# Attention: the mixing products of both batch halves issued together in every second step

## What was changed

`mix` now runs only in odd steps, for the first group of a pair, and does the products of both batch halves one behind the other: 32 in the program, 64 matmul instructions. Even steps have no mixing. Each half still raises `mixed` once, and the waits that stood before the first half stand before both. What follows the last step mixes once instead of three times.

```diff
             def mix(i, G):
 
-                bh = G % 2
                 m = i * (GROUPS // 2) + G // 2
                 p = G // NG % 2
                 if G % NG == 0:
                     pe.wait_ge(v_head, 2 * i + G // NG + 1)
-                if bh == 0:
-                    pe.wait_ge(placed_dve, 2 * BY_DVE * (m + 1))
-                    pe.wait_ge(placed_act, 2 * (GRP - BY_DVE) * (m + 1))
-                    if m > 0:
-                        pe.wait_ge(taken, m)
-                    else:
-                        pe.wait_ge(mix_clear, 1)
-                for j in range(JT):
+                pe.wait_ge(placed_dve, 2 * BY_DVE * (m + 1))
+                pe.wait_ge(placed_act, 2 * (GRP - BY_DVE) * (m + 1))
+                if m > 0:
+                    pe.wait_ge(taken, m)
+                else:
+                    pe.wait_ge(mix_clear, 1)
+                for bh in range(2):
+                  for j in range(JT):
                     for c in range(GRP):
                         b = bh * GRP + c
                         last = mm(mixed_ps[32 * c:32 * c + SUMS, bh * P:(bh + 1) * P], vh[:, p, j, b, :],
                                   probT[G // 2 % 2][:, j, :, :].rearrange("p t (w b v) -> p b (t w) v", w=W4, b=NB)[:, b, :, :],
                                   start=(j == 0), stop=(j == JT - 1))
-                last.then_inc(mixed, 1)
+                  last.then_inc(mixed, 1)
...
             def pair(i):
                 for G in range(GROUPS):
                     score(i, G)
-                    if before(i, G - 3):
+                    if G % 2 == 1 and before(i, G - 3):
                         mix(i, G - 3)
                     if before(i, G - 1):
                         turn(i, G - 1)
...
             done = HEADS // 2
-            mix(done, -3)
             turn(done, -1)
             mix(done, -2)
-            mix(done, -1)
```

## What the kernel has to compute

```python
scores = jnp.einsum('bhqd,bhkd->bhqk', q, k) * scale
rel = jnp.einsum('bhqd,hrd->bhqr', q, table)
idx = jnp.arange(s)[:, None] - jnp.arange(s)[None, :] + (s - 1)
rpe_scores = jnp.take_along_axis(rel, jnp.broadcast_to(idx[None, None], (b, H, s, s)), axis=-1)
attn = jax.nn.softmax(scores + rpe_scores, axis=-1)
ctx = jnp.einsum('bhqk,bhkd->bhqd', attn, v)
```

## The kernel as it stood

| | |
|---|---|
| time, median of 3 runs | 1769.18 us (1765.44 to 1771.01) |
| profiled execution, own time | 1774.53 us |
| its span | 1772.8 us |
| TensorE (PE) busy, whole span | 1475.9 us (83%) |
| VectorE (DVE) busy | 1319.8 us (74%) |
| ScalarE (ACT) busy | 931.7 us (53%) |
| GpSimd (POOL) busy | 602.3 us (34%) |

### Its profile

The page is one execution under the profiler, slowest core; times in us unless marked ns, Lnnn a source line. Parts: engine busy times, 40 slices in busy tenths (PEclk is TensorE's granted clock), DMA queues, the critical chain, the costliest instruction groups (busy, mean ns, idle before and its releaser), DMA issues. The chain is left out here.

```text
span 1772.8 us, 41862 instructions
## 1 busy us (share of the span) xinstructions
PE 1475.9 (83%) x15118; PEld 999.0 (56%) x15118; DVE 1319.8 (74%) x3621; ACT 931.7 (53%) x2167; POOL 602.3 (34%) x584
## 2 busy tenths in 40 slices
PE   4277677767699588999999999999999975979990
PEld 2277677667564244555555555555555544657770
DVE  6899999999549844676666666666667658748886
ACT  7555555555120125666666666666666631336660
POOL 0876676663003134211111111111111004373345
PEclk7688887888779799999999999999999986889995
DMA  2400000000000011111111111111111000038962
GB/s 72 137 2 1 1 1 1 1 1 1 13 0 1 18 11 30 31 29 28 32 32 26 26 27 30 31 30 31 31 31 28 5 15 9 17 109 226 242 173 87
DMA packets 150357, 71.54 MB, mean 40 GB/s; under 512 B 95234, under 2 KB 135700, under 8 KB 150164
## 3 DMA queue, kind: packets, MB, share of 16 engines
q1 hardware_dynamic: 145492, 60.62, 15.6%
q0 software_dynamic: 4096, 8.40, 1.6%
q10 hardware_dynamic: 576, 0.07, 0.0%
HBM read 38.11 MB, written 18.35 MB: 32 GB/s over the span
## 5 line engine op out<-in xcount | busy, mean ns | idle before, releaser
L1239 DVE TENSOR_REDUCE ntop<-score 128x1 f32<-128x512 f32 x512 | 318.1, 683 | 253.0 <-PE score L1120 253.0
L1198 ACT ACTIVATE prob<-score,ntop 128x512 f32<-128x512 f32 x512 | 317.7, 688 | 269.6 <-DVE ntop L1239 269.6
L440 ACT ACTIVATE hist<-zp 128x168 f32<-128x168 f32 (+1 forms) x768 | 224.4, 313 | 171.6 <-DVE zp L408 170.9
L1156 PE MATMUL turned<-ident,prob 128*128 128x128 f32 x2048 | 268.5, 280 | 1.4 <-DVE probT L1182 1.4
L490 PEld LDWEIGHTS py<-hist,diagC 128*128 128x128 f32 x2048 | 261.7, 213 | 0.0
L490 PE MATMUL py<-hist,diagC 128*128 128x128 f32 x2048 | 261.4, 296 | 0.0
L1120 PE MATMUL score<-ks,qs 64*128 64x512 f32 x1024 | 257.7, 622 | 0.0
L1156 PEld LDWEIGHTS turned<-ident,prob 128*128 128x128 f32 x2048 | 219.0, 141 | 49.4 <-issue 27.4
L460 POOL TENSOR_TENSOR xb<-xc,Bm 128x1024 f32<-128x1024 f32 x128 | 244.9, 1951 | 1.3
L403 DVE TENSOR_TENSOR gp<-hist,Ap 128x168 f32<-128x168 f32 (+1 forms) x768 | 231.0, 331 | 15.2 <-POOL xb L460 15.2
L408 DVE TENSOR_TENSOR zp<-gp,xb 128x168 f32<-128x168 f32 (+1 forms) x768 | 234.7, 336 | 0.0
(11 more groups left out here) (304 smaller groups left out, 1637.3 us busy)
## 6 DMA issues: line engine op xcount, KB each, us to landing
w<-in_ew SPq DMA_DIRECT2D x46, 320.0 KB, 3.6
tb<-in_table SPq DMA_DIRECT2D x64, 127.1 KB
sorted_h<-nought SPq DMA_DIRECT2D x2, 2944.0 KB, 17.2
xs<-sorted_h SPq DMA_DIRECT2D x46, 128.0 KB
sorted_y<-ysb SPq DMA_DIRECT2D x46, 128.0 KB, 3.4
rel_q<-q_sb SPq DMA_DIRECT2D x256, 8.0 KB
ks<-k_sb SPq DMA_DIRECT2D x32, 128.0 KB
key_q<-q_sb SPq DMA_DIRECT2D x248, 8.0 KB
```

The source lines that it names most:

```text
L440: nc.scalar.activation(hist[:, par, u, lo:hi], zp[j][:, 0:hi - lo], ACT.Tanh)\
L1156: last = nc.tensor.transpose(turned_ps[BANK[e]][:, j * P:(j + 1) * P], prob[G % 2][e][:, j * P:(j + 1) * P], ident[:, :])
L1198: nc.scalar.activation(prob[G % 2][e][:, :], score_ps[r][:, :], ACT.Exp, bias=ntop[:, G % 2, e:e + 1]).then_inc(prob_ready, 1)
L1239: v.tensor_reduce(ntop[:, G % 2, e:e + 1], score_ps[r][:, :], AX.X, ALU.max, negate=True)\
```

## On the chip

Run time went up by 2.9%.

The changed kernel takes 1821.67 us (median of 10 runs, 1815.78 to 1830.95) against 1767.94 us of the kernel before, measured again beside it (10 runs). The ratio is 1.0293, with a 95% interval of 1.0262 to 1.0325: 53.7 us slower.

The account below looks back on a forecast made before the run. The prediction took TensorE to bound attention. Odd steps +1.00 us and even steps -0.06 us made 0.94 us a pair, times 64 = 60 us; 1769.2 + 60 = 1829 us, range 1815 to 1840.

Parts of the forecast that it names:

- TensorE bounds the steps of the kernel before: Attention, two neighbouring steps of 6.01 us: TensorE claimed busy for all 6.01 us, at a granted clock of 1.00.
- the even step would give back 0 to 0.1 us: Even step: loses 1.00 us of mixing but saves only 0 to 0.1 us, its last four transposes waiting for VectorE's copy.
- the copy starts when the maxima end: Even step, kernel before: VectorE's copy starts at 1013.28, when four score maxima end, not when its transposes do.
- the odd step grows by 1.00 us: Odd step: with 64 products before its transposes it waits for nothing new and grows by the whole 1.00 us.
- 0.9 us of idle time in 13 costs no clock: Pair of steps, changed kernel: TensorE idles about 0.9 us in 13, expected too little to cost clock.
- The sum of 60 us: All 64 pairs of attention steps: +1.00 - 0.06 = 0.94 us a pair, 60 us slower in all.
- The way to no change: Even step: last four transposes don't hang on the copy, whole 1.00 us returns, 1768 us; within 0.3% had chance 0.05.

## Afterwards

### Why the prediction was right, and where its terms were off

The measured cause first: in the changed kernel every second step of attention has 5.11 us of work for TensorE and still lasts 6.00 us, since the last four transposes wait 0.89 us for a copy on VectorE that stands behind four maxima of the same step's scores. The other step got that work on top and grew from 6.01 to 6.89 us. A pair of steps went from 12.02 to 12.89 us, and 64 times 0.87 is 56 us, beside 54.0 us more of attention in the two profiles and 53.7 us more in the medians. With nothing but the maxima of those steps cut to half the keys, so that VectorE's row of work ended 0.87 us sooner, the changed kernel took 1767.3 us, as the kernel before does (ratio 0.9987, interval 0.9968 to 1.0006). The same cut in the kernel before changed nothing (0.9983, interval 0.9964 to 1.0003). So it is this row of work on VectorE that kept the even step from getting shorter, and not the joining of 64 products that cost the time.

Point by point:

- That TensorE bounds the steps of the kernel before: right. It is busy for 6.01 of 6.01 us, and halving the maxima on VectorE bought nothing there. The Trainium skill, Perfetto Trace Analysis, section Tensor Engine Instruction (MATMUL, LD_WEIGHTS), says that the end of a TensorE instruction in a profile is estimated from its size, not observed. The lengths of steps are taken from start to start for that reason, and the trace agrees with the page: 16 transposes are shown as 2.10 us, and the next products start 2.02 to 2.03 us after the first of them.
- That the even step would give back 0 to 0.1 us of the 1.00 us taken out, as the last four transposes wait for VectorE's copy: right. It gave back 0.01 us. The estimate had been 0.06 us. It had left out that the transposes restart only 0.06 us after the copy's end (1031.37 to 1031.43), and that from their restart to the next step the last four take 0.59 us (1031.43 to 1032.02), where a quarter of an unbroken row of sixteen is 0.51.
- That in the kernel before the copy starts when the maxima end, and not when its transposes do: half right. Both end together there. With the maxima of even steps cut to half the keys the copy in the kernel before still started 0.70 us after the transposes began, against 0.69 us. With VectorE's take of the mixed tile (0.42 us) put ahead of the copy, and no product moved, the even step of the kernel before grew by 0.32 us to 6.33 and the time by 18.1 us to 1784.7 us: VectorE had next to no slack there.
- That the odd step grows by 1.00 us: this term was too large. It grew by 0.88 us. A row of 32 products took 1.00 us and a row of 64 took 1.87 (1022.12 to 1023.99), so about 0.13 us of each row belongs to its ends and not to its products, and joining two rows saves it once. With the second 32 products moved behind the transposes of the same odd step, that step took 7.01 us instead of 6.89 and the kernel 1831.9 us. The Trainium skill, TensorEngine Tiling (Array Packing), section Key Properties, states that changing the tiling mode drains TensorE; the mixing products have weights of 128x16, the ones ahead of them 64x128 and the transposes behind them 128x128. The trace agrees in that the two ends of such a row together have a price, the 0.13 us, though it doesn't show that a drain is what is paid for.
- That 0.9 us of idle time in 13 costs no clock: right, the granted clock is 1.00 in both steps, as it was before.
- The sum of 60 us came out as 54. By the steps it is 56: the odd step's 0.12 us takes 7.7 us off, and the 0.05 us that the even step gave back less than estimated puts 3.2 us on. The way to no change, that the last four transposes don't hang on the copy and the even step gives back all it lost, didn't happen with the maxima as they are; with the maxima halved the whole 0.87 us did come back, and the pair took 12.01 us.

What the prediction had not seen is a second result of the same row on VectorE. With the copy put ahead of the fourth maximum in the changed kernel the even step fell to 5.40 us, as the chain through the copy says, but the next step waited for the fourth exponential and took 7.53 us: 1824.1 us in all. The same order in the kernel before cost 48 us (1814.9 us). What holds the step is the whole row of four maxima and a copy: TensorE needs the copy for its last four transposes, and the exponential behind the last maximum for the next step's products. How short an even step could become with VectorE out of the way altogether wasn't tried; at 5.12 us the copy still held the last four transposes, by some 0.1 us (2.13 us from the first transpose to the next step, against 2.02 to 2.03 unbroken).

### What to carry to other kernels

Where an engine is busy for all of a step, look for the chain through the other engines that takes just as long: work moved out of that step can come back as a wait, and in the step that gets it, it costs nearly its full time (0.88 of 1.00 us here). A change that keeps the sum of the work but makes the steps uneven can pay, in the light ones, for the longest chain through the other engines. An engine's idle time doesn't say that the order of its work is free: VectorE idled about 1.3 us or more in each step, and 0.33 us of delay at the wrong place cost 1%.

### What the runs showed of the hardware that was not expected

- The relative products of four tiles, on four groups of 32 rows, run side by side. The last tile's 8 of 32 products came 0.73 us after the first (weights loaded at 1025.86 against 1025.13), and the whole lasted 1.72 us instead of 1.07, so 0.65 us more: the last 8 by themselves took 0.99 us (1025.86 to 1026.85), nearly as long as all 32. A late last tile had been expected to cost the next step nothing.
- A maximum over 256 instead of 512 columns was not half as long: four in a row took 1.61 us against 2.48, and one 0.42 us against 0.68.
- A row of 32 products with weights of 16 columns has about 0.13 us of cost at its ends, beside 0.87 us for the products themselves.
